# The first expert stage of a four-layer network: chunks outside, experts inside

### Which function is being tuned?

```python
HIDDEN, NUM_EXPERTS, CAPACITY_FACTOR = 128, 8, 1.25
logits = x @ gate_w.T
probs = jax.nn.softmax(logits, axis=-1)
top2_w, top2_idx = jax.lax.top_k(probs, 2)
cap = int(CAPACITY_FACTOR * T / E)
counts = jnp.bincount(top2_idx.reshape(-1), length=E)
keep = (counts <= cap).astype(x.dtype)
comb = jnp.zeros((T, E), dtype=x.dtype).at[jnp.arange(T)[:, None], top2_idx].add(top2_w)
comb = comb * keep[None, :]
h = jax.nn.relu(jnp.einsum('th,ehf->tef', x, W1) + b1[None, :, :])
y = jnp.einsum('teh,ehf->tef', h, W2) + b2[None, :, :]
out = jnp.einsum('te,tef->tf', comb, y)
```

### What does the change do?

The loops change places: chunks are outside and experts inside. The weights of all eight experts are loaded at once, split by GpSimd before the first chunk, and kept in SBUF. The gate's weights are loaded by chunk (all experts, 2 MB) in place of by expert, for the first chunk in four pieces of two experts. VectorE now adds the first bias and multiplies by the gate's weight while it takes the first product out of PSUM (`weigh`); since weights are not negative the relu can follow. ScalarE applies the relu to that, rounded, and a second time as float for the six experts whose remainder GpSimd takes; for experts 1 and 5 VectorE forms relu and remainder in one instruction. The second products of all eight experts, and a product of the weights with the second biases, accumulate in one PSUM bank. The second product runs four units behind the first. The norm of a chunk is worked off within the two chunks that follow.

```diff
--- before.py
+++ after.py
@@ experts_ffn: sizes and buffers @@
-def experts_ffn(nc, net, name, hid, gelu, by_probs, shared, last=False):
+def experts_ffn(nc, net, name):
...
+    W1, W2, B1, EW = 0, P, 2 * P, 2 * P
+    BANKS, BEHIND = 4, 4
+    LOW_DVE = (1, 5)
+    LOW_POOL = tuple(e for e in range(E) if e not in LOW_DVE)
...
-        acc = sb("acc", [P, NC * CH])
-        e_raw = [sb(f"e_raw{i}", [P, B2 + 1]) for i in range(2)]
-        e_bias = [sb(f"e_bias{i}", [P, KT + 1]) for i in range(2)]
-        e_hi = [sb(f"e_hi{i}", [P, EW], F32R) for i in range(2)]
-        e_lo = [sb(f"e_lo{i}", [P, EW], F32R) for i in range(2)]
-        wt = [sb(f"wt{i}", [P, NC * CH]) for i in range(2)]
-        h = [sb(f"h{i}", [P, CH]) for i in range(ROUND)]
-        h_hi = [sb(f"h_hi{i}", [P, CH], F32R) for i in range(ROUND)]
-        h_lo = [sb(f"h_lo{i}", [P, CH], F32R) for i in range(ROUND)]
-        yw = [sb(f"yw{i}", [P, CH]) for i in range(2)]
+        e_raw = sb("e_raw", [P, E, EW + 2])
+        e_hi, e_lo = sb("e_hi", [P, E, EW], F32R), sb("e_lo", [P, E, EW], F32R)
+        b2 = sb("b2", [E, P])
+        rows = [sb(f"rows{i}", [E, CH]) for i in range(2)]
+        wt = [sb(f"wt{i}", [P, E, CH]) for i in range(2)]
+        t = [sb(f"t{i}", [P, CH]) for i in range(BANKS)]
+        h = [sb(f"h{i}", [P, CH]) for i in range(2)]
+        h_hi = [sb(f"h_hi{e}", [P, CH], F32R) for e in range(E)]
+        h_lo = [sb(f"h_lo{e}", [P, CH], F32R) for e in range(E)]
...
@@ the order of the work: chunks c, two to a turn of the loop @@
+        def pairs(eng, body):
+
+            body(0, 0, 0)
+            body(1, 1, 0)
+            with eng.Fori(1, NC // 2 - 1) as q:
+                body(2 * q, 0, q)
+                body(2 * q + 1, 1, q)
+            body(NC - 2, 0, NC // 2 - 1)
+            body(NC - 1, 1, NC // 2 - 1)
...
@@ SyncE @@
+                def load_rows(c, i):
+                    sp.dma_start(rows[i][:], weight_rows[:, bass.ds(c, 1)].rearrange("e a j p -> e (a j p)")
+                                 ).then_inc(rows_loaded[i], 16)
+
+                def spread(c, e0, e1):
+                    part = weight_rows[e0:e1, bass.ds(c, 1)].rearrange("e a j p -> a e (j p)")
+                    return part.broadcast_to([P, e1 - e0, CH])
+
+                def body(c, i, q):
+                    if not isinstance(c, int) or 0 < c < NC - 1:
+                        wait(sp, t_ready, c * E)
+                        sp.dma_start(wt[1 - i][:], spread(c + 1, 0, E)).then_inc(wt_loaded[1 - i], 16)
+                        wait(sp, down_done, (c - 1) * E + 1)
+                        load_rows(c + 1, 1 - i)
+                    if some(c - 2):
+                        norm.sp_save(sp, c - 2)
+
+                sp.dma_start(e_raw[:], dram["w"].rearrange("e p n -> p e n")).then_inc(e_loaded, 16)
                 sp.dma_start(iota8[:], dram["iota8"]).then_inc(iota_loaded, 16)
-                def load(e, i):
-                    sp.dma_start(e_raw[i][:], dram["w"][bass.ds(e, 1)].rearrange("a p n -> p (a n)")
-                                 ).then_inc(e_loaded[i], 16)
-
-                def load_row(e, i):
-                    row = weight_rows[bass.ds(e, 1)].rearrange("a c j p -> a (c j p)")
-                    sp.dma_start(wt[i][:], row.broadcast_to([P, NC * CH])).then_inc(wt_loaded[i], 16)
-
-                def next_expert(e, i):
-                    sp.wait_ge(e_ready, e - 1)
-                    load(e, i)
-                    sp.wait_ge(yw_ready, (e - 1) * NC)
-                    load_row(e, i)
-
-                load(0, 0)
-                load(1, 1)
+                sp.dma_start(b2[:], dram["b2"]).then_inc(b2_loaded, 16)
...
+                for k in range(E // 2):
+                    sp.dma_start(wt[0][:, 2 * k:2 * k + 2, :], spread(0, 2 * k, 2 * k + 2)).then_inc(wt_first[k], 16)
+                load_rows(0, 0)
+                sp.dma_start(wt[1][:], spread(1, 0, E)).then_inc(wt_loaded[1], 16)
+                load_rows(1, 1)
+                pairs(sp, body)
+                norm.sp_save(sp, NC - 2)
+                norm.sp_save(sp, NC - 1)
...
@@ GpSimd @@
+                def body(c, i, q):
+                    for e in range(E):
+                        if e in LOW_POOL:
+                            k = LOW_POOL.index(e)
+                            pool.wait_ge(h_hi_ready, c * E + e + 1)
+                            settle(pool, net)
+                            pool.tensor_tensor(h_lo[e][:], h[k % 2][:], h_hi[e][:].bitcast(F32),
+                                               ALU.subtract).then_inc(lo_pool, 1)
+                    if some(c - 1):
+                        norm.pool_root(pool, c - 1)
+
                 pool.memset(ones[:], 1.0).then_inc(made, 1)
+                pool.wait_ge(e_loaded, 16)
+                for e in range(E):
+                    pool.tensor_copy(e_hi[:, e, :], e_raw[:, e, 0:EW]).then_inc(e_hi_ready, 1)
                     pool.wait_ge(e_hi_ready, e + 1)
+                    pool.tensor_tensor(e_lo[:, e, :], e_raw[:, e, 0:EW], e_hi[:, e, :].bitcast(F32),
                                        ALU.subtract).then_inc(e_ready, 1)
+                pairs(pool, body)
+                norm.pool_root(pool, NC - 1)
...
-                    pool.tensor_tensor(acc[:, at(c)], acc[:, at(c)], yw[k % 2][:], ALU.add).then_inc(acc_ready, 1)
...
@@ TensorE @@
+                def up(c, e):
+                    wait(pe, t_ready, c * E + e + 1 - BANKS)
+                    product3(pe, H[e % BANKS][:], e_hi[:, e, W1:W1 + P], e_lo[:, e, W1:W1 + P],
                              net.x_hi[:, at(c)], net.x_lo[:, at(c)]).then_inc(h_full, 1)
+                def biases(i, c, q):
+                    pe.wait_ge(rows_loaded[i], 16 * q + 16)
+                    wait(pe, norm.y_staged, c - 1)
+                    pe.matmul(Y[i][:], b2[:], rows[i][:], start=True, stop=False)
+
+                def down(c, i, e):
+                    if e in LOW_POOL:
+                        pe.wait_ge(lo_pool, c * len(LOW_POOL) + LOW_POOL.index(e) + 1)
+                    else:
+                        pe.wait_ge(lo_dve, c * len(LOW_DVE) + LOW_DVE.index(e) + 1)
+                    product3(pe, Y[i][:], e_hi[:, e, W2:W2 + P], e_lo[:, e, W2:W2 + P], h_hi[e][:], h_lo[e][:],
+                             start=False, stop=e == E - 1).then_inc(down_done, 1)
+
+                def body(c, i, q):
+                    for e in range(E):
+                        up(c, e)
+                        if e < BEHIND:
+                            if some(c - 1):
+                                down(c - 1, 1 - i, e + E - BEHIND)
+                        else:
+                            if e == BEHIND:
+                                biases(i, c, q)
+                            down(c, i, e - BEHIND)
+                        if e == 4 and some(c - 2):
+                            norm.pe_turn_x(pe, c - 2, TX)
+                        if e == 6 and some(c - 1):
+                            norm.pe_turn_y(pe, c - 1, TY)
...
+                pe.wait_ge(e_ready, E)
+                pe.wait_ge(b2_loaded, 16)
+                pairs(pe, body)
+                for e in range(E - BEHIND, E):
+                    down(NC - 1, 1, e)
+                norm.pe_turn_x(pe, NC - 2, TX)
+                norm.pe_turn_y(pe, NC - 1, TY)
+                norm.pe_turn_x(pe, NC - 1, TX)
@@ ScalarE @@
+                def y(c, i):
+                    act.wait_ge(down_done, (c + 1) * E)
                     wait(act, norm.y_turned, c)
+                    act.activation(net.y_stage[:], Y[i][:], ACT.Copy).then_inc(norm.y_staged, 1)
+
+                def rounded(c, e):
+                    act.wait_ge(t_ready, c * E + e + 1)
+                    wait(act, down_done, (c - 1) * E + e + 1)
+                    if e in LOW_POOL:
+                        k = LOW_POOL.index(e)
+                        wait(act, lo_pool, c * len(LOW_POOL) + k - 1)
+                        act.activation(h[k % 2][:], t[e % BANKS][:], ACT.Relu)
+                    act.activation(h_hi[e][:], t[e % BANKS][:], ACT.Relu).then_inc(h_hi_ready, 1)
+
+                def body(c, i, q):
+                    for e in range(E):
+                        rounded(c, e)
+                        if e == 4 and some(c - 1):
+                            y(c - 1, 1 - i)
+                        if e == 4 and some(c - 2):
+                            norm.act_hi(act, c - 2, TX)
...
@@ VectorE @@
+                def weigh(c, i, q, e):
+                    if isinstance(c, int) and c == 0:
+                        if e % 2 == 0:
+                            dve.wait_ge(wt_first[e // 2], 16)
+                    elif e == 0:
+                        dve.wait_ge(wt_loaded[i], 16 * q + 16 * i)
+                    dve.wait_ge(h_full, c * E + e + 1)
+                    wait(dve, h_hi_ready, c * E + e + 1 - BANKS)
+                    if (e + BANKS) % E in LOW_DVE:
```

(96 more changed lines are left out.)

179 lines of the change are left out of this document (35 added, 144 removed).

### Where does the old version spend its time?

One profiled execution on the slowest core, in us unless ns is written; L12 is line 12 of the kernel. 1 busy time (PEld: TensorE's weight loads), 2 busy tenths in 40 slices (PEclk: granted clock), 3 DMA queues, 4 the chain that ended last, 5 costly groups with the idle time before them and its releaser, 6 DMA issues. The chain is left out here.

```text
span 2350.9 us, 39089 instructions
## 1 busy us (share of the span) xinstructions
PE 1851.6 (79%) x11188; PEld 1364.8 (58%) x11188; DVE 1591.1 (68%) x4705; ACT 1250.7 (53%) x2205; POOL 933.0 (40%) x1279
## 2 busy tenths in 40 slices
PE   4888888488556999979999999929954877659990
PEld 3666666355335777646666666518843765547770
DVE  4888888488775556467777777637755766546774
ACT  3666666266334545446656666508854222148883
POOL 3776767198214444310011111135651033331673
PEclk6999999699667999979999999959975999879995
DMA  4111111142004455410011101035732000033653
GB/s 137 28 28 31 27 27 28 37 163 113 35 27 123 148 181 183 153 28 19 24 28 31 31 27 31 24 107 201 244 106 70 5 27 27 27 108 115 215 189 111
DMA packets 94096, 191.92 MB, mean 82 GB/s; under 512 B 15372, under 2 KB 54223, under 8 KB 86816
## 3 DMA queue, kind: packets, MB, share of 16 engines
q1 hardware_dynamic: 75712, 142.38, 18.9%
q0 software_dynamic: 18272, 48.21, 6.3%
HBM read 105.04 MB, written 57.72 MB: 69 GB/s over the span
## 5 line engine op out<-in xcount | busy, mean ns | idle before, releaser
L1071 ACT ACTIVATE L_attn_probs<-L_attn_SE 128x384 f32<-128x384 f32 (+1 forms) x640 | 331.2, 538 | 298.6 <-PE L_attn_SE L877 176.5
L348 POOL TENSOR_TENSOR rstd<-ve,m_half 128x4 f32<-128x4 f32 x48 | 51.9, 1081 | 668.6 <-DVE ve L342 668.3
L850 PE MATMUL L_attn_SM<-L_attn_k_head,L_attn_q_st 128*128 128x256 f32 (+2 forms) x1024 | 279.8, 347 | 38.7 <-DVE L_attn_mx L1184 16.7
L859 PE MATMUL L_attn_SE<-L_attn_qm_st,L_attn_k_head 128*128 128x256 f32 (+2 forms) x1024 | 281.2, 344 | 11.7 <-DVE L_attn_qm_st L1206 7.9
L2747 POOL DMA_INDIRECT token_y<-L_ffn_ytok,L_ffn_home x184 | 197.9, 1076 | 187.9 <-DVE L_ffn_ytok L2958 140.2
L1181 DVE TENSOR_REDUCE L_attn_mx<-L_attn_SM 128x1 f32<-128x512 f32 (+3 forms) x512 | 229.1, 484 | 63.6 <-PE L_attn_SM L869 60.6
L850 PEld LDWEIGHTS L_attn_SM<-L_attn_k_head,L_attn_q_st 128*128 128x128 f32 x1024 | 174.0, 194 | 112.6 <-DVE L_attn_mx L1184 43.3
L1184 DVE CUSTOM_DVE_ANT_0 L_attn_SM<-L_attn_SM,L_attn_max_mask 128x256 f32<-128x256 f32 (+1 forms) x512 | 187.3, 418 | 55.7 <-PE L_attn_SM L850 53.7
L3006 DVE TENSOR_TENSOR L_ffn_h_lo<-L_ffn_h,L_ffn_h_hi 128x512 fp32r<-128x512 f32 x216 | 150.8, 698 | 76.4 <-ACT L_ffn_h_hi L2842 72.6
L859 PEld LDWEIGHTS L_attn_SE<-L_attn_qm_st,L_attn_k_head 128*128 128x128 f32 x1024 | 166.5, 193 | 54.1 <-ACT L_attn_probs L1071 25.4
L2841 ACT ACTIVATE L_ffn_h<-L_ffn_H,L_ffn_ew 128x512 f32<-128x512 f32 x216 | 149.7, 693 | 83.9 <-PE L_ffn_H L485 76.8
(11 more groups left out here) (438 smaller groups left out, 4952.8 us busy)
## 6 DMA issues: line engine op xcount, KB each, us to landing
L_ffn_ew<-split_w SPq DMA_DIRECT2D x47, 1026.5 KB, 5.3
split_w<-es_both POOLq DMA_DIRECT2D x34, 512.0 KB, 4.9
slot_x<-es_zero SPq DMA_DIRECT2D x8, 2080.0 KB, 10.3
L_attn_k_head<-L_attn_k_st SPq DMA_DIRECT2D x256, 64.0 KB, 2.0
L_ffn_wt<-L_ffn_weight_rows SPq DMA_DIRECT2D x8, 2048.0 KB, 7.0
x_tok<-x_new SPq DMA_DIRECT2D x48, 256.0 KB, 2.3
L_ffn_xs<-slot_x SPq DMA_DIRECT2D x46, 260.0 KB
es_raw<-in_L_ffn_w POOLq DMA_DIRECT2D x34, 256.0 KB, 4.5
```

Of the source, the lines that this page charges most:

```text
L850: mm = pe.matmul(SM[s % 2][:, col:col + nb * P], q_st[g % 2][:, a * P:(a + 1) * P], k_head[g][:, r, b0 * P:(b0 + nb) * P], start=k == 0, s ...
L859: mm = pe.matmul(SE[s % NSE][:, col:col + nb * P], k_head[g][:, r, a * P:(a + 1) * P], qm_st[g % 2][:, b0 * P:(b0 + nb) * P], start=k == 0 ...
L1071: act.activation(probs[(g * N + s) % NP][:, lo:hi], SE[s % NSE][:, lo:hi], ACT.Exp).then_inc(exp_done, 1)
```

### How fast was the old version?

| what | us |
|---|---|
| median of 3 executions (2357.43 to 2361.61) | 2359.43 |
| the profiled execution, its own time | 2352.58 |
| its span | 2350.9 |
| the gate's first instruction of the stage | 432.1 |
| first add into the accumulator | 473.5 |
| last instruction of the stage (VectorE, `x_lo`) ends | 630.3 |
| from one matmul of 512 columns to the next, steady part | 0.23 |
| the same, last expert | 0.43 |

### Faster or slower?

Change in run time: -0.98%.

The kernel takes 2335.78 us (median of 4 executions, 2333.83 to 2337.96) against 2358.70 us for the kernel before (4 executions, 2357.43 to 2361.61): a ratio of 0.9902, with a 95% interval of 0.9888 to 0.9917, or 22.9 us less.

A forecast was written before the change was run, and what follows sets the result against it. GpSimd's adds were taken to bound the stage before. Eight chunks (118 us) and a tail of about 13 us make about 131 us instead of 157, 26 us less: 2333 us predicted, range 2318 to 2348.

The forecast's parts named there:

- the adds set the pace: In seven of eight experts, GpSimd's adds into the accumulator, 1.73 us each, set the pace: 56 adds take 97 us.
- the length of the steady chunk and of the tail: After the change: 16 us for each of six chunks, then a tail of about 13 us (last product, norm, turns).
- The way in which it would have been slower: Gaps in a chunk keep TensorE at its lower clock: about 24 us a chunk, kernel 2394 us; slower had chance 0.07.
- what makes a chunk 16 us: In each full chunk VectorE, 13 us busy, stands still some 2 us until ScalarE has rounded the earlier layer-norm output.
- the first chunk: At the start of the chunk loop, the first chunk takes 10 us and the second 12, having less norm.
- smaller first loads: At the stage's start, smaller first loads of weights give back 2 or 3 us; a cold TensorE takes as much.
- norms "where other work hides them": Layer norms, carried by the last expert at 5.7 us an add, are spread over all chunks, hidden by other work.

### Why was the prediction right, and which of its terms were wrong?

**Main cause.** The change is 22.9 us faster (2335.78 against 2358.70 us, ratio 0.9902) because it takes the 64 adds into the accumulator off GpSimd. It is shown from both sides, each against the kernel before on the same chip: the kernel before with its adds merely cut to an eighth of their columns took 30.7 us less than the kernel before (2332.51 us, ratio 0.9874); the changed kernel with an add of 128 × 512 put back for each expert and chunk took 37.7 us more than without it by the ratios (2373.03 us, 1.0065 against 0.9902). GpSimd was busy for 19.9 of 20 us in the steady part before, for 10 to 12.4 after the change, and for 19.4 with the adds put back.

**The sum of the stage.** Three kernels divide the 20.7 us by which the stage became shorter, by one profile of each (200.0 to 179.3). Without adds, with the weights loaded in long runs and all norms bare at the end, it took 182.2 us: −17.8 us. With the norms spread over the chunks it took 173.5: −8.7. With the weights loaded in runs of 2 KB, as the change has it, 179.3: +5.8.

**Right: the adds set the pace.** The prediction had GpSimd's add of 1.73 us as the pace of seven experts, 97 us for 56 adds. GpSimd did set the pace, but the 56 adds took 102.9 us, since it also splits the weights of the next expert between them. The prediction already saw VectorE's subtraction at 1.05 us beside GpSimd. The adds caused that: with the adds cut, it took 682 ns instead of 1050, and a unit some 1.44 us instead of 1.84. The weighing, with one input in PSUM, took 742 ns before and 750 with the adds cut. The Trainium skill ("SBUF — State Buffer", section "SBUF: two separate sides") says that VectorE and GpSimd share one pair of SBUF ports, as an exclusive lock held for a whole instruction, and that a VectorE instruction takes part where it has two SBUF inputs, against a GpSimd instruction that reads SBUF, or runs in a mode that uses two ports. The trace agrees for the subtraction, with two SBUF inputs (1050 against 682 ns), and for the weighing, with one input in SBUF (742 and 750 ns). The norm's scaling, whose one tensor input is in SBUF, also went from 517 to 1061 ns when the adds were put back; by that statement it would have to run in the mode with two ports, which no row here shows.

**Right: the length of the steady chunk and of the tail; TensorE mostly kept its clock.** 16 us were given for each of six chunks, and they took 15.7; 13 us for the tail, and it took 12.5. The way in which it would have been slower, with TensorE at its lower level of 1.2 GHz all along, did not come: the granted clock was 1.00, the level of 2.4 GHz, from 500 to 520 and from 560 to 580 us, and 0.91 from 520 to 560. In three of the six chunks it fell to 1.2 GHz for some 3 us, when TensorE had stood still for nearly 1.6 us for the norm's scaling; these chunks took 15.8 us on average and the others 15.6. Between 470 and 480 us, around the 6.8 us in which TensorE stood still for a load, and in the tail from 600 us on it was 0.50.

**Wrong: what makes a chunk 16 us.** The prediction's step was that VectorE, 13 us full, stands still once a chunk until ScalarE has rounded the earlier norm's output, some 2 us. VectorE was busy for 12.7 us a chunk, and those waits are there, 1.3 us on average and 1.8 at the longest. But with the instruction that waits moved behind two more weighings, the waits fell from 10.5 to 3.6 us and the time did not move (ratio 0.9905 against 0.9902); 6.8 us of other waits came instead. The size was right and the reason was not; that it came close is luck. What the runs show is that, with long runs of weights, a chunk without any norm takes 12.4 us, with VectorE waiting for TensorE, and one with a norm 15.9, 3.5 us more. In the changed kernel TensorE itself waits 1.2 us a chunk for the norm's scaling, almost its only wait there; a kernel that takes this wait away was not tried. What makes up the rest of the 3.5 us stays open.

**Wrong: the first chunk.** The prediction took 10 us for it, and it took 20.0; the second took 13.5 instead of 12. Of the 9 us by which the sum from the first weighing to the end came out too small (140.1 us instead of 131), this is all: 10.0 + 1.5, less 1.9 for the six chunks and 0.5 for the tail. The step that failed was that smaller first loads give back 2 or 3 us and a cold TensorE takes as much. The first weighing did come 3.2 us earlier, 1.4 of them by the smaller load and 1.8 by a shorter gate. But the loads that followed were slow: 2 MB took 14.3 us to land instead of 7.0, with a partition's 16 KB in eight separate runs of 2 KB. With the weights stored so that it is one run, 2 MB took 8.5 us and the first chunk 13.8. What TensorE's lower clock took of the first chunk was not measured by itself. That TensorE stood for a small load behind the large ones was not the cause: with that load issued first, its wait went, VectorE stood 9.51 us for the next 2 MB, and the chunk took 20.7 us. The Trainium skill ("DMA: Bandwidth & Descriptors", section "Measured (HBM→SBUF, 128 partitions, SWDGE, issued from GpSimd)") asks for transfers of 1 MiB or more for three quarters of peak, and measures 341 GB/s at 1 MB from another queue. The trace shows that size of the transfer isn't enough here: while loads of 2 MB were under way, some 170 GB/s moved in runs of 2 KB (502 to 510 us), and 412 in runs of 16 KB in the kernel before (467 to 475 us). Whether the length of the runs or their distance of 16 KB in DRAM does it was not separated.

**Half right: norms "where other work hides them".** A bare norm costs 4.6 us, and inside a chunk it still costs 3.5, so eight of them hide little. Spreading them is worth 8.7 us in the stage, half of the 17.8 us that came without them.

**Why the total still came close.** 2333 us were forecast and 2335.78 came, in part by luck. From the first weighing to the end the gain was 17.5 us (157.6 to 140.1) rather than 26. The 3.2 us of the earlier start are not in the forecast's sum as a gain, and 2.2 us more lie between the medians than between the two profiled stages; no run places these. Together they cover some 5 of the 9 us by which the sum was too small.

### What carries over to other kernels?

Where an elementwise step can ride along in PSUM accumulation, count with its own time also what it does to the engine beside it: here an add of 1.73 us on GpSimd made VectorE's subtraction 1.05 us instead of 0.68. When loops are exchanged, look at how each load's bytes lie in DRAM after the exchange: the same 2 MB took twice as long when a partition's 16 KB were no longer in one piece, and it showed only at the start, in the first chunk. Before work is spread "into gaps", measure a round of the loop without it; 3.5 of 4.6 us of a norm were still paid inside a loop that seemed to have room.

### What did the hardware show that was not expected?

- The loss beside GpSimd is not VectorE's alone. GpSimd's add of 128 × 512 took 1.26 us at the shortest and 1.73 at the median in the kernel before, and its subtraction of the same size 1.31 us on average after the change, where VectorE has fewer instructions with two SBUF inputs. Cut to 64 columns, the add still took 698 ns at the median and 311 at the shortest.
- The four scalings of a norm, with one tensor input, take 2.06 us together inside a chunk of the changed kernel (at 520.03 us), where GpSimd is at its subtractions, 4.91 with the adds put back (at 553.17 us), and 1.11 where all norms follow the last product. TensorE waits for these scalings (7.4 us in six chunks).
- The loads in runs of 2 KB kept the DMA engines 77 to 83% busy for the whole first half of the loop (480 to 532 us) at 149 to 164 GB/s; in the kernel before they moved 412 GB/s at a share of 97% (467 to 475 us). So the busy share of DMA said little of the bytes moved.
- With all norms placed after the last product, the attention loop of the third layer, whose code was the same, took 518.7 us from its first to its last row maximum instead of 493.2, with four gaps of VectorE (18.9 us) for which the profile shows no cause. No other kernel here has such gaps there. The kernel was slower than the one before (ratio 1.0023) while the edited stage was 17.8 us shorter. The cause was not tested; it is a reason to read an edit in its own stage as well as in the total.
